# Perceiver blocks on one core: where VectorE's probability splits, older splits and lag matrices stand in an attention step

## The edit

In the attention, VectorE now takes the low half of `ptr` in the step in which TensorE transposes it, and the reciprocal of step n in step n; before, both were done in the next step, behind its maximum. The `wo2` splits of the step before and the diagonal lag matrices now stand between the maximum and the low half. In `attention_step`, `y3` of the last group stands behind `cc`. In the MLP, GpSimd splits a part of the down weights behind chunks 8 to 10 and no longer behind 7 to 9.

```diff
@@ attention_step
-    if g == G1 - 1 and s >= NB - 2:
-        order.append(("y3", g, s - (NB - 2)))
     if n >= 4 and n % 2 == 0:
         pair = (n - 4) // 2
         order.append(("cc", pair // T, pair % T))
+    if g == G1 - 1 and s >= NB - 2:
+        order.append(("y3", g, s - (NB - 2)))
@@ VectorE
-            def probs_low(n):
-                if n >= 2:
-                    x = ("ptr", (n - 2) // NB, (n - 2) % NB)
-                    ...
-                    low(dst[:, 1, :, :]..., x, ptw_high, n - 1, dst[:, 0, :, :]...)
-                if n < NB * G1:
-                    u = 16 * (n % 4)
-                    dve.wait_ge(*emptied(("sc", n // NB, n % NB)))
-                    dve.reciprocal(mxs[:, u + 4:u + 6], mxs[:, u + 2:u + 4]).then_inc(recip_made, 1)
+            def step_lags(n):
+                step = n - NB * (G1 - 1)
+                if step == 0:
+                    dve.wait_ge(*full(("sc", G1 - 2, NB - 1)))
+                    dve.wait_ge(*full(("qp", G1 - 1, HG - 1)))
+                if 0 <= step < KC:
+                    lag_matrices(step % 2, 1 + step // 2 * 2)
             for n in range(STEPS):
                 u = 16 * (n % 4)
-                if n < NB * G1:
-                    ...
-                    dve.tensor_reduce(mxs[:, u:u + 2], ..., ALU.max, negate=True).then_inc(max_made, 1)
-                if n in (NB * (G1 - 1) + 5, NB * (G1 - 1) + 6):
-                    h = 2 * (n - NB * (G1 - 1) - 5)
-                    fold_low1(("wo2", G1 - 1, h))
-                    fold_low1(("wo2", G1 - 1, h + 1))
-                if n > 0:
-                    probs_low(n - 1)
-                if n == NB * G1:
-                    add_to_x(("y3", G1 - 1, 1), 1)
-                    x_stats(1)
                 for x in attention_step(n):
-                    if x[0] == "cc":
+                    if x[0] == "sc":
+                        dve.wait_ge(*full(x))
+                        dve.tensor_reduce(mxs[:, u:u + 2], ..., ALU.max, negate=True).then_inc(max_made, 1)
+                        if n > 0:
+                            for y in attention_step(n - 1):
+                                if y[0] == "wo2":
+                                    fold_low1(y)
+                            step_lags(n - 1)
+                    elif x[0] == "ptr":
+                        b = x[2]
+                        low(ptw[b % 4][:, 1, :, :]..., x, ptw_high, n - 1, ptw[b % 4][:, 0, :, :]...)
+                        if n < NB * G1:
+                            dve.wait_ge(*emptied(("sc", n // NB, n % NB)))
+                            dve.reciprocal(mxs[:, u + 4:u + 6], mxs[:, u + 2:u + 4]).then_inc(recip_made, 1)
+                        if n == NB * G1:
+                            add_to_x(("y3", G1 - 1, 1), 1)
+                            x_stats(1)
+                    elif x[0] == "cc":
                         output_low(x)
                     ...
-                    elif x[0] not in ("sc", "ptr") and x[:2] != ("wo2", G1 - 1):
+                    elif x[0] != "wo2":
                         fold_low1(x)
-                if n == NB * (G1 - 1):
-                    dve.wait_ge(*full(("sc", G1 - 2, NB - 1)))
-                    dve.wait_ge(*full(("qp", G1 - 1, HG - 1)))
-                step = n - NB * (G1 - 1)
-                if 0 <= step < KC:
-                    lag_matrices(step % 2, 1 + step // 2 * 2)
-            probs_low(STEPS - 1)
+                if n < 2:
+                    dve.wait_ge(*emptied(("sc", 0, n)))
+                    dve.reciprocal(mxs[:, u + 4:u + 6], mxs[:, u + 2:u + 4]).then_inc(recip_made, 1)
@@ GpSimd
-                if 7 <= f < 10:
-                    j = f - 7
+                if f >= 8:
+                    j = f - 8
                     w = slice(2048 * j, 2048 * j + 512 * min(4, NF - 4 * j))
                     pool.wait_ge(wd_high, j + 1)
                     low_rest(WDT[:, NF * 512:][:, w], WDF[:, w], WDT[:, w]).then_inc(wd_split, 1)
```

More of the change, by code:

```diff
@@ L1756, in output_low @@
                     psum(x)[:, :].rearrange("p (b h q) -> p b h q", b=2, h=HG))
-            def probs_low(n):
-                if n >= 2:
-                    x = ("ptr", (n - 2) // NB, (n - 2) % NB)
-                    dst = ptw[(n - 2) % 4]
-                    low(dst[:, 1, :, :].rearrange("p k n -> p (k n)"), x, ptw_high, n - 1,
-                        dst[:, 0, :, :].rearrange("p k n -> p (k n)"))
-                if n < NB * G1:
-                    u = 16 * (n % 4)
-                    dve.wait_ge(*emptied(("sc", n // NB, n % NB)))
-                    dve.reciprocal(mxs[:, u + 4:u + 6], mxs[:, u + 2:u + 4]).then_inc(recip_made, 1)
+            def step_lags(n):
[5 more added lines that the diff above has]
+                    lag_matrices(step % 2, 1 + step // 2 * 2)
@@ L1781, in _ @@
-                if n > 0:
-                    probs_low(n - 1)
-                if n == NB * G1:
-                    add_to_x(("y3", G1 - 1, 1), 1)
-                    x_stats(1)
-                for x in attention_step(n):
-                    if x[0] == "cc":
+                for x in attention_step(n):
+                    if x[0] == "sc":
+                        dve.wait_ge(*full(x))
+                        dve.tensor_reduce(mxs[:, u:u + 2], psum(x)[:, :].rearrange("p (i k) -> p i k", i=2),
+                                          AX_X, ALU.max, negate=True).then_inc(max_made, 1)
+                        if n > 0:
[5 more added lines that the diff above has]
+                        b = x[2]
+                        low(ptw[b % 4][:, 1, :, :].rearrange("p k n -> p (k n)"), x, ptw_high, n - 1,
+                            ptw[b % 4][:, 0, :, :].rearrange("p k n -> p (k n)"))
+                        if n < NB * G1:
[5 more added lines that the diff above has]
+                    elif x[0] == "cc":
```

## The computation

```python
x = x + _L0_xattn_ref(_layernorm(x), ctx_512, ...)
x = x + _L0_attn_ref(_layernorm(x), ...)
x = x + _L0_ffn_ref(_layernorm(x), ...)
x = x + _L1_xattn_ref(_layernorm(x), ctx_512, ...)
x = x + _L1_attn_ref(_layernorm(x), ...)
x = x + _L1_ffn_ref(_layernorm(x), ...)

def _L1_xattn_ref(hidden_q, kv_c, Wq, w_kc_q, w_kc_kv, W_qr, W_kr, Wo):
    ...
    scores = jnp.einsum('bhsr,bhlr->bhsl', q_r, k_r)
    attn = jax.nn.softmax(scores, axis=-1)
    ctx_c = jnp.einsum('bhsl,bld->bhsd', attn, kv_rope)
    ctx_lat = jnp.einsum('bhsd,hkd->bshk', ctx_c, w_kc_kv)
    return ctx_lat.reshape(b, s, H * K) @ Wo.T
```

## Where the time went without the edit

| what | us |
|---|---|
| three runs | 595.88, 595.12, 592.41 (median 595.12) |
| the profiled execution: its own time, its span | 593.26, 591.1 |
| TensorE busy | 546.1 (92%) |
| VectorE busy | 360.4 (61%) |
| ScalarE busy | 273.5 (46%) |
| GpSimd busy | 150.3 (25%) |
| chain that ended last: TensorE, VectorE, ScalarE | 57%, 26%, 8% |
| one score maximum (L1775, VectorE) | 0.684, 32 of them |
| one exponential of 128x256 (L1308, ScalarE) | 0.474, 32 of them |
| one scaling of 128x256 (L2004, GpSimd) | 0.478, 64 of them |

### One profiled run, no edit

The page is one execution under the profiler, slowest core; times in us unless marked ns, Lnnn a source line. Parts: engine busy times, 40 slices in busy tenths (PEclk is TensorE's granted clock), DMA queues, the critical chain, the costliest instruction groups (busy, mean ns, idle before and its releaser), DMA issues.

```text
span 591.1 us, 7760 instructions
## 1 busy us (share of the span) xinstructions
PE 546.1 (92%) x2910; PEld 436.7 (74%) x2910; DVE 360.4 (61%) x739; ACT 273.5 (46%) x508; POOL 150.3 (25%) x173
## 2 busy tenths in 40 slices
PE   4998999998899998999899889789898999989997
PEld 2665757776789867888698677579877777767775
DVE  5597499688799965544744666579557344444400
ACT  5865222558944436543643534343245444563300
POOL 6230100502572052121121136110020242784000
PEclk9999999999999999999999899799898999999999
DMA  8330403240240406004200010301004332110000
GB/s 358 165 143 1 183 31 142 97 188 1 74 202 2 152 0 241 1 1 151 68 24 1 11 79 0 136 1 50 1 1 187 121 111 90 49 50 1 2 35 35
DMA packets 7381, 47.08 MB, mean 80 GB/s; under 512 B 817, under 2 KB 1073, under 8 KB 4273
## 3 DMA queue, kind: packets, MB, share of 16 engines
q1 hardware_dynamic: 7344, 46.59, 20.8%
HBM read 45.54 MB, written 1.05 MB: 79 GB/s over the span
## 4 chain that ended last, share of the span: by engine, by line
PE 57%; DVE 26%; ACT 8%; issue 5%; POOL 2%; DMA 1%; SPq 0%; DVEq 0%; ACTq 0%; POOLq 0%
PE bank L469 11%; PE bank L471 10%; PE bank L470 10%; PE bank L558 3%; PE bank L683 2%; DVE STG L1884 2%; PE bank L1013 2%; PE bank L1012 2%; PE bank L1011 2%; PE bank L480 2%; DVE CONST L1568 2%; PE bank L732 2%; PE bank L771 2%; DVE CONST L1775 1%; PE bank L808 1%
## 5 line engine op out<-in xcount | busy, mean ns | idle before, releaser
L2004 POOL TENSOR_SCALAR PW<-PW,CONST 128x256 f32<-128x256 f32 x64 | 29.8, 478 | 133.1 <-DVE CONST L1768 133.1
L1943 POOL TENSOR_TENSOR RING<-STG,RING 128x512 fp32r<-128x512 f32 (+1 forms) x27 | 32.5, 1229 | 97.0 <-ACT RING L1342 54.0
L469 PE MATMUL bank<-XT,RING 128*128 128x512 f32 (+1 forms) x104 | 38.6, 372 | 7.1 <-POOL RING L1943 2.8
L1884 DVE TENSOR_TENSOR STG<-STG,bank 128x512 f32<-128x512 f32 x33 | 22.5, 682 | 34.8 <-ACT STG L1376 34.7
L1972 POOL TENSOR_SCALAR STG<-STG,CONST 128x512 f32<-128x512 f32 x24 | 19.5, 833 | 73.5 <-DVE CONST L1576 73.5
L1308 ACT ACTIVATE PW<-bank,CONST 128x256 f32<-128x256 f32 x32 | 15.2, 474 | 48.9 <-DVE CONST L1775 48.9
L471 PE MATMUL bank<-XT,RING 128*128 128x512 f32 (+1 forms) x104 | 37.5, 360 | 0.0
L470 PE MATMUL bank<-XT,RING 128*128 128x512 f32 (+1 forms) x104 | 37.4, 360 | 0.0
L1467 DVE TENSOR_TENSOR X<-X,bank 128x512 f32<-128x512 f32 x24 | 16.4, 684 | 28.7 <-PE bank L471 25.0
L683 PE MATMUL bank<-FCT,XT 128*128 128x512 f32 x128 | 31.5, 397 | 0.7 <-ACT HB L1214 0.5
L711 PE MATMUL bank<-PJT,HT 128*128 128x512 f32 x128 | 30.4, 394 | 0.3 <-issue 0.3
(11 more groups left out here) (308 smaller groups left out, 1603.1 us busy)
## 6 DMA issues: line engine op xcount, KB each, us to landing
STG<-in_queries SPq DMA_DIRECT2D x4, 2176.0 KB, 8.6
STG<-in_mlp SPq DMA_DIRECT2D x11, 704.0 KB, 4.2
STG<-in_values SPq DMA_DIRECT2D x4, 1280.0 KB, 6.4
STG<-in_fc SPq DMA_DIRECT2D x4, 1024.0 KB, 5.9
STG<-in_pj SPq DMA_DIRECT2D x4, 1024.0 KB, 4.8
STG<-in_fold_qk SPq DMA_DIRECT2D x1, 2048.0 KB, 11.5
STG<-in_fold_vo SPq DMA_DIRECT2D x1, 2048.0 KB, 7.5
WDF<-in_wd SPq DMA_DIRECT2D x2, 1024.0 KB, 6.8
```

Of the source, the lines that this page charges most:

```text
L469: pe.matmul(o, w[0], m[0], start=start, stop=False, skip_group_check=shared)
L1884: dve.tensor_tensor(hh[k % 2], sg[k % 2], bank[bank_of[x] + 1][:, :], ALU.mult).then_inc(*freed(x))
L1943: last = pool.tensor_tensor(dst[:, s], raw[:, s], high[:, s].bitcast(F32), ALU.subtract)
L2004: last = pool.tensor_scalar(pw[:, b % 4, i, :], pw[:, b % 4, i, :], mxs[:, u + 4 + i:u + 5 + i], 1.0, ALU.mult, ALU.mult)
```

## Forecast, written ahead of the run

TensorE was taken to bound the time, so only its stops and lowered clock could be won. 8.5 (attention stops) + 1.5 (clock) + 1.5 (MLP) = 11.5 us off 595.12 gave 584.0 us, range 577 to 590.

## Timing with the edit

Change in run time: -2.9%.

The kernel after took 575.97, 576.32, 576.37 and 577.14 us (median 576.35) against a median of 594.94 us before: the ratio is 0.9707, with a 95% interval of 0.9684 to 0.973, so it is faster by 2.9%. Taken on the 595.12 us from which the forecast started, the ratio gives 577.7 us, just inside the range's lower end.

A forecast was written before the change was run, and what follows sets the result against it.

The forecast's parts named there:

- The stops: Attention: with low half and reciprocal taken earlier, TensorE's 10.8 us of stops go almost entirely; 8.5 us counted.
- The older splits and the lag matrices: Attention: older splits and the 2.5 us diagonal matrices fall into time in which VectorE waits for ScalarE; no separate size.
- The case for slower: Attention: in-step wait for ScalarE, some 1.7 us a step, bounds VectorE's order; about 606 us; slower by over 1%: 0.04.
- the clock: Attention's two windows with most idle TensorE: about 1.7 and 3.4 us lost to lowered clock, 1.5 us counted back.
- The down weights: Gated MLP's last chunks: ring chunk's split goes before the down-weight split; of 2.8 us of TensorE stops, 1.5 us counted.

## Review

### Why the prediction had the right direction and less than the size

The main cause of the gain is that TensorE's stops in the attention fell from 14.8 to 6.6 us and 5.1 us of lowered clock there came back, and that took the two parts of the attention's change together. VectorE's low half of the transposed probabilities and its reciprocal, both taken in their own step and not in the next, with everything else in its old place, brought 0.66% (590.8 against 594.33 us); the older splits, the lag matrices and the last y3 in their new places, with the two still late, brought nothing on balance (594.24 against 593.71 us); the down weights one chunk later alone brought 0.51% (590.93 against 594.33 us). These three add up to about 1.0%, and all together measured 2.9% (576.35 against 594.94 us). Once both results are early, the place of the lag matrices is worth some 9.5 us by the traces, and that of y3 about 2 us.

- The stops were to go because both results come a step too late. That is what happened: TensorE's stops released by the probabilities' low half fell from 7.2 us to none, and those for scaled probabilities from 4.2 to 1.4 us, while the others grew from 3.4 to 5.2 us; so the attention has 8.2 us less of stops, where 8.5 were counted. The prediction left open what a late low half holds up: mostly not the data but a PSUM bank, which a later product needs (5.8 of the 7.15 us).
- The older splits and the lag matrices were said to fall into time in which VectorE waits anyway. That was right, and it was given no term of its own, though it decides. (The matrices were put at 2.5 us each; in the kernel before one of the four took 2.53 us and the others 1.22 to 1.24.) With both results in their own step and the matrices left behind them, VectorE idled for 1.57 us a step, needed 5.04 us from one maximum to the next in place of 3.80, and came so far behind that TensorE stopped once for 4.12 and once for 3.03 us. Of the 8.7 us that this kernel had won by step 27, 3.1 us were left at the end of the attention.
- The case for slower was that the in-step wait for ScalarE (1.7 us) makes VectorE's order the bound, with VectorE busy 15.25 of 21 us in its heaviest window. (By share it was busier at the attention's end: 11.25 of 14 us from 388 to 402 us.) The wait is real (1.57 us), and without the moves it does bound the last group; with them the wait is filled, and VectorE, busy 17.64 of 19 us there, keeps up well enough: TensorE is busy 18.68 of these 19 us.
- The step that failed in size is the clock. It was counted with 1.5 us "as coming back with the stops", though two stretches of the attention (325 to 346 and 367 to 388 us of the kernel before, with a mean granted clock of 0.92 and 0.84) had lost 1.7 and 3.4 us to it. In the first of them the clock stood at 0.50 from 333.0 to 336.3 us, the lower of TensorE's two levels (1.2 of 2.4 GHz), soon behind a stop of 1.53 us that ended at 331.4. All of these 5.1 us came back, and with them 1.2 us more in two later stretches that the change does not touch. The mean granted clock was 0.980 to 0.991 in every run of the kernel before and 0.994 to 0.999 in those of the kernel after. Over the span that is 591.1 x (1 - 0.986) = 8.3 us lost before and 573.8 x (1 - 0.999) = 0.6 us after in the profiled runs, 7.7 us between them, and TensorE's busy time fell by 7.9 us. The Trainium skill's page "TensorE: Matmul & The Clock Gate", section "Terms", reckons the penalty in the same way, as the throttled time times the share of pulses that are held back; the traces agree, with 7.7 us by this reckoning and 7.9 us by the busy time.
- The down weights were counted with 1.5 us; the traces show 2.4 us around those chunks, and the run with that alone 0.3% to 0.7%.

What stays open is when the clock falls. In the kernel before it fell in a stretch with a stop of 2.69 us and in one with 2.57 us, after the attention (stretch and its length; busy us of TensorE, its weight loads, VectorE, ScalarE and GpSimd; granted clock, DMA share, GB/s):

```profile
420.00:426.00 6.00, 5.08 (x30) 5.11 (x31) 2.50 (x6) 1.09 (x1) 0.00 (x0) 0.72 0.00 0
450.00:456.00 6.00, 3.85 (x10) 3.03 (x11) 3.66 (x7) 3.85 (x8) 0.00 (x0) 0.72 0.92 352
```

In the kernel after the same matmuls, with the same two stops, ran at full clock:

```profile
406.00:412.00 6.00, 4.74 (x40) 4.77 (x41) 3.49 (x7) 1.44 (x2) 0.00 (x0) 1.00 0.00 0
435.00:441.00 6.00, 3.09 (x12) 2.14 (x13) 3.67 (x6) 3.84 (x8) 0.00 (x0) 1.00 0.87 326
```

So the length of a stop alone does not tell whether the clock falls, and these 1.2 us are no sure gain of the change: with y3 put back ahead of cc the clock fell once more in the first of the two stretches.

### What to carry to other kernels

When an engine that works in strict order gets a result earlier by waiting for another engine in the same step, look for older work to put into that wait; here the earlier results were worth 0.66% and the fillers nothing on balance by themselves, and together they made most of 2.9%. Look at what the stopped instruction reads: if it is not the releaser's output, look for a buffer that it waits for, as the PSUM bank here, and free that earlier. And put a stretch with a lowered clock next to the stops that go at its whole loss when setting the range. Here it came back in full only with the full change: with parts of the attention's change the mean clock stayed at 0.980 to 0.991.

### What the runs showed of the hardware that was not expected

The same lag matrix (128x1024) took VectorE from 1.22 to 2.75 us. The long ones go with GpSimd, which builds its own lag matrices, and the two met in the kernel before already: of VectorE's four matrices three took 1.22 to 1.24 us there, and the fourth began 0.45 us behind one of GpSimd's (start, length, engine, line, operation):

```profile
363.18 2.53 DVE L1749 TENSOR_TENSOR LAGL<-CONST,LAG 128x1024 fp32r<-128x1024 f32 x1
```

In the kernel with both results in their own step and the old places, VectorE and GpSimd:

```profile
342.57 2.75 DVE L1749 TENSOR_TENSOR LAGH<-CONST,LAG 128x1024 fp32r<-128x1024 f32 x1
```

```profile
342.34 1.90 POOL L2012 TENSOR_TENSOR LAGH<-CONST,LAG 128x1024 fp32r<-128x1024 f32 x1
349.25 2.86 POOL L2012 TENSOR_TENSOR LAGL<-CONST,LAG 128x1024 fp32r<-128x1024 f32 x1
```

VectorE started 0.23 us behind GpSimd and ended 1.08 us after it (345.32 against 344.24), not far from the 1.22 us that it takes alone. At 348.86 us it was first: there VectorE took 1.49 and GpSimd, 0.39 us behind it, 2.86 us in place of 1.90. In the kernel after, GpSimd is first at all four of VectorE's matrices: they took 6.2 us before and 9.3 us after. The Trainium skill's page "SBUF — State Buffer", section "SBUF: two separate sides", has it that the port pair these two engines share is locked for a whole instruction by whoever starts first, also when a VectorE operation has two inputs in SBUF and the GpSimd operation reads SBUF; these rows agree: whichever began second ended about its own time after the first, VectorE 1.1 us and GpSimd 1.8 us.
